# Graph network kernel: four one-hot buffers for two, later running sums, and the second normalisation inside the node network

**Trace summary.** The page is one execution under the profiler, slowest core; times in us unless marked ns, Lnnn a source line. Parts: engine busy times, 40 slices in busy tenths (PEclk is TensorE's granted clock), DMA queues, the critical chain, the costliest instruction groups (busy, mean ns, idle before and its releaser), DMA issues. The chain is left out here.

```text
span 7112.4 us, 211486 instructions
## 1 busy us (share of the span) xinstructions
PE 5593.9 (79%) x85008; PEld 3672.8 (52%) x85008; DVE 4268.5 (60%) x12554; ACT 714.0 (10%) x1689; POOL 1697.3 (24%) x1739
## 2 busy tenths in 40 slices
PE   1356555555555556479999999999999999999998
PEld 1345444444444445346455565656555565656564
DVE  6455555555555557376666666666666666666665
ACT  0122222222222223000000000000000000000000
POOL 4555555555555552500000000000000000000000
PEclk9866667666666667689999999999999999999999
DMA  4322222222222222135555555555555555555555
GB/s 115 75 71 79 71 75 75 79 71 76 74 79 71 77 75 94 27 145 188 206 192 192 206 190 204 192 199 188 204 192 199 200 189 202 193 199 190 199 193 173
DMA packets 442864, 1016.61 MB, mean 143 GB/s; under 512 B 253162, under 2 KB 371914, under 8 KB 387354
## 3 DMA queue, kind: packets, MB, share of 16 engines
q1 hardware_dynamic: 386938, 968.76, 38.7%
q0 software_dynamic: 54944, 33.96, 2.9%
HBM read 838.78 MB, written 176.58 MB: 143 GB/s over the span
## 5 line engine op out<-in xcount | busy, mean ns | idle before, releaser
L1819 PE MATMUL banks_fast<-count_units_fast,feature_parts_fast 128*32 128x512 fp8e3 x70608 | 3826.0, 379 | 51.5 <-DVE count_units_fast L1714 46.9
L1819 PEld LDWEIGHTS banks_fast<-count_units_fast,feature_parts_fast 128*32 128x32 bf16 x70608 | 2159.7, 97 | 1694.7 <-issue 57.7
L1713 DVE TENSOR_SCALAR count_units_fast<-packed_ring_fast 128x512 int32<-128x512 int32 x2949 | 1256.7, 426 | 1429.1 <-PE banks_fast L1819 1389.0
L142 POOL DMA_INDIRECT rows_fast<-row_table,idx_fast x1456 | 1408.4, 967 | 1031.8 <-ACT count_stage_fast L1282 604.9
L1714 DVE TENSOR_SCALAR count_units_fast<-packed_ring_fast 128x512 int32<-128x512 int32 x2949 | 1238.5, 420 | 0.0
L1378 PE MATMUL banks_fast<-w1a_b1a_fast,turn_fast 49*128 49x96 f32 x3136 | 394.3, 391 | 934.4 <-ACT turn_fast L1287 620.2
L1226 DVE TENSOR_SCALAR window_place_hot_fast<-iota_wide_fast,local_keys_fast,target_weight_fast 128x196 bf16<-128x196 f16 x3136 | 937.9, 345 | 0.0
L1378 PEld LDWEIGHTS banks_fast<-w1a_b1a_fast,turn_fast 49*128 49x128 f32 x3136 | 311.0, 274 | 1043.0 <-issue 666.5
L1343 PE MATMUL banks_fast<-window_place_hot_fast,window_src_hot_fast 128*128 128x196 bf16 x3136 | 731.4, 328 | 28.9 <-DVE window_place_hot_fast L1226 24.9
L1349 PE MATMUL banks_fast<-window_place_hot_fast,window_src_hot_fast 128*128 128x196 bf16 x3136 | 712.0, 321 | 1.8 <-issue 1.6
L1222 DVE TENSOR_TENSOR window_src_hot_fast<-iota_by_windows_fast,window_keys_fast 128x1024 bf16<-128x1024 bf16 x392 | 269.8, 688 | 532.8 <-remote 414.6
(11 more groups left out here) (278 smaller groups left out, 1686.5 us busy)
## 6 DMA issues: line engine op xcount, KB each, us to landing
packed_ring_fast<-edge_counts SPq DMA_DIRECT2D x422, 1792.0 KB, 7.3
edge_counts<-count_stage_fast SPq DMA_DIRECT2D x100, 784.0 KB
running_sums<-run_sums_fast SPq DMA_DIRECT2D x100, 768.0 KB
rows_fast<-row_table,idx_fast POOLq DMA_INDIRECT x1456
rows_fast<-attrs_padded SPq DMA_DIRECT2D x98, 128.0 KB
attrs_padded<-in_edge_attr SPq DMA_DIRECT2D x1, 12500.0 KB
rows_fast<-row_table,src_ends_fast POOLq DMA_INDIRECT x112
row_table<-h_nodes_fast SPq DMA_DIRECT2D x1, 1568.0 KB, 5.2
```

The source lines that it names most:

```text
L142: pool.indirect_dma_start(out=self.rows[:, r, c, 0:DN], out_offset=None, in_=b.dram.table, in_offset=bass.IndirectOffsetOnAxis(ap=idx[:, c ...
L1713: nc.vector.tensor_scalar(to[..., 0:P // 8], of, NIBBLES, None, ALU.bitwise_and)
L1819: last = nc.tensor.matmul(b.banks[at:at + DN, SWEEP[m % 2], 0:COLS], parts[:, side, j, k * DN:(k + 1) * DN], of_strip.bitcast(FP8), start= ...
```

**Starting point.**

| what | value |
|---|---|
| time, median of 3 | 7094.46 us (7093.25 to 7094.91) |
| the profiled execution | 7113.91 us, span 7112.4 us |
| TensorE busy | 5593.9 us (79%) |
| VectorE busy | 4268.5 us (60%) |
| ScalarE busy | 714.0 us (10%) |
| GpSimd busy | 1697.3 us (24%) |
| DMA | 1016.61 MB, mean 143 GB/s |

**Reference program.**

```python
h = relu(layernorm(x))
m = relu(concat([h[src], edge_attr], 1) @ w1a + b1a) @ w1b + b1b     # 96 wide, one per edge
agg = segment_sum(m, dst) / max(count(dst), 1)[:, None]
x = x + relu(concat([h, agg], 1) @ w2a + b2a) @ w2b + b2b
h = relu(layernorm(x)); f = h
for _ in range(10):
    f = f * out_deg(src)[:, None] ** -0.5
    f = segment_sum(f[src], dst) * in_deg(dst)[:, None] ** -0.5
    f = 0.9 * f + 0.1 * h
return x + f
```

**Patch.** The one-hot buffers hold four quarters in place of two. The running sums of the group before are made in the second and third quarter in place of the first and second. The indices of a group's gathers are copied one group later, and GpSimd waits accordingly. The arithmetic on the out-degrees moves from the end of the edge loop to the node network, behind two carry tiles, so that the carry matmuls have two inputs in turn. The second normalisation, the product with the out-degree factor and the split into three parts are made there too, for two node groups at a time, and the whole-array forms of them are removed. To make room, the array of parts is allocated for the whole kernel, and early scratch tiles, the byte stage and the gathered last rows lie in it.

```diff
+        part_hot = sb("window_src_hot", [P, Q, P, QW], BF16)
         iota_by_windows = sb("iota_by_windows", [P, P, QW], BF16)
-        place_hot = sb("window_place_hot", [P, 2, QW, WC], BF16)
-        stage = sb("count_stage", [P, SLOTS, J, P // 2], U8)
+        place_hot = sb("window_place_hot", [P, Q, QW, WC], BF16)
+        stage = spare[:, 0:SLOTS * J * P // 8].bitcast(U8).rearrange("p (s j c) -> p s j c", s=SLOTS, j=J)
...
-                pool.wait_ge(indexed, g + 1)
+                pool.wait_ge(indexed, g + 2)
...
                         dve.wait_ge(hot_used, g * (WG // 2) + (q + 1) * (QW // 2))
                         if q == Q // 2:
-                            nc.vector.tensor_copy(idx[:, r, :], edges.src[:, bass.ds((g + AHEAD_GROUPS) * G, G)]).then_inc(indexed, 1)
-                        nc.vector.tensor_tensor(part_hot[:, q % 2, :, :], iota_by_windows[:, :, :],
+                            nc.vector.tensor_copy(idx[:, r - 1 if r else AHEAD_GROUPS - 1, :], edges.src[:, bass.ds((g + AHEAD_GROUPS - 1) * G, G)]).then_inc(indexed, 1)
+                        nc.vector.tensor_tensor(part_hot[:, q, :, :], iota_by_windows[:, :, :],
                                                 keys[:, s * WG + q * QW:s * WG + (q + 1) * QW].unsqueeze(1).broadcast_to([P, P, QW]), ALU.is_equal)
                         for w in range(QW):
                             at = s * WG + q * QW + w
-                            nc.vector.tensor_scalar(place_hot[:, q % 2, w, :], iota_w[:, :], local[:, at:at + 1],
+                            nc.vector.tensor_scalar(place_hot[:, q, w, :], iota_w[:, :], local[:, at:at + 1],
                                                     weight[:, at:at + 1], ALU.is_equal, ALU.mult).then_inc(hot, 1)
-                            if q * QW + w < G:
-                                add_run(1 - s, g, q * QW + w)
+                            if 0 <= q * QW + w - QW < G:
+                                add_run(1 - s, g, q * QW + w - QW)
...
-            nc.vector.tensor_scalar(out_int[:, 1, :], out_int[:, 1, :], 4, None, ALU.logical_shift_right).then_inc(tailed, 1)
-            dve.wait_ge(tailed, 3)
...
-            pe.sem_inc(hot_used, SLOTS * (QW // 2))
+            pe.sem_inc(hot_used, Q * (QW // 2))
...
-                        m = (r // (QW // 2)) % 2
+                        m = r // (QW // 2)
...
+            spread_tail(0)
+            spread_tail(1)
+            nc.vector.tensor_scalar(out_int[:, 1, :], out_int[:, 1, :], 4, None, ALU.logical_shift_right).then_inc(out_read, 1)
+            dve.wait_ge(out_read, 1)
+            nc.vector.tensor_scalar(low_int[:, :, :], out_int[:, :, :], int(HIGH) - 1, None, ALU.bitwise_and).then_inc(out_read, 1)
+            nc.vector.tensor_scalar(out_int[:, :, :], out_int[:, :, :], 8, None, ALU.logical_shift_right).then_inc(out_read, 1)
+            dve.wait_ge(out_read, 3)
...
+            inverse_root(nc, dve, b.src_norm[:, :], b.out_cap[:, :], out_term[:, :], out_read, 13)
+
+            for third in range(DH // DN):
...
+            def normalise(k):
+
+                at, before = slice(k * NORM_TILES, (k + 1) * NORM_TILES), k * NORM_STEPS
+                xs, hs, fs = x[:, at, :], h[:, at, :], f[:, at, :]
+                dve.wait_ge(out_added, 2 * (k + 1))
+                nc.vector.tensor_reduce(mean[:, :], xs, AX.X, ALU.add).then_inc(normed, 1)
+                dve.wait_ge(normed, before + 1)
+                nc.vector.tensor_scalar(mean[:, :], mean[:, :], 1.0 / DN, None, ALU.mult).then_inc(normed, 1)
+                dve.wait_ge(normed, before + 2)
+                nc.vector.tensor_tensor(hs, xs, mean[:, :].unsqueeze(2).broadcast_to([P, NORM_TILES, DN]), ALU.subtract).then_inc(normed, 1)
+                dve.wait_ge(normed, before + 3)
+                nc.vector.tensor_tensor(fs, hs, hs, ALU.mult).then_inc(normed, 1)
+                dve.wait_ge(normed, before + 4)
+                nc.vector.tensor_reduce(var[:, :], fs, AX.X, ALU.add).then_inc(normed, 1)
+                dve.wait_ge(normed, before + 5)
+                nc.vector.tensor_scalar(var[:, :], var[:, :], 1.0 / DN, EPS, ALU.mult, ALU.add).then_inc(normed, 1)
+                dve.wait_ge(rooted, k + 1)
+                inverse_root(nc, dve, mean[:, :], var[:, :], term[:, :], normed, before + 6)
+                nc.vector.tensor_tensor(hs, hs, mean[:, :].unsqueeze(2).broadcast_to([P, NORM_TILES, DN]), ALU.mult).then_inc(normed, 1)
+                dve.wait_ge(normed, before + 12)
+                nc.vector.tensor_scalar(hs, hs, 0.0, None, ALU.max).then_inc(normed, 1)
+                dve.wait_ge(normed, before + 13)
+                nc.vector.tensor_tensor(fs, hs, b.src_norm[:, at].unsqueeze(2).broadcast_to([P, NORM_TILES, DN]), ALU.mult).then_inc(normed, 1)
+                for part in range(SPLITS):
+                    to = parts[:, 0, at, part * DN:(part + 1) * DN]
+                    dve.wait_ge(normed, before + 14 + 2 * part)
+                    nc.vector.tensor_copy(to, fs).then_inc(normed, 1)
+                    if part < SPLITS - 1:
+                        dve.wait_ge(normed, before + 15 + 2 * part)
+                        nc.vector.tensor_tensor(fs, fs, to, ALU.subtract).then_inc(normed, 1)
+                dve.wait_ge(normed, before + NORM_STEPS)
+
+            for g in range(GROUPS + SKEW):
                 if g < GROUPS:
                     form(g)
-                if g >= 2:
-                    add(g - 2)
+                if g >= SKEW:
+                    add(g - SKEW)
+                    if (g - SKEW) % 2:
+                        normalise((g - SKEW) // 2)
...
+                if g >= SKEW and (g - SKEW) % 2:
+                    k = (g - SKEW) // 2
+                    act.wait_ge(normed, k * NORM_STEPS + 6)
+                    nc.scalar.sqrt(mean[:, :], var[:, :]).then_inc(rooted, 1)
+                if g < GROUPS:
+                    rectify(g)
...
-            nc.vector.tensor_tensor(per_node(b.f[:, :]), per_node(b.h[:, :]), spread_over(b.src_norm[:, :]), ALU.mult).then_inc(prepared, 1)
-            for k in range(SPLITS):
-                dve.wait_ge(prepared, BASE + 2 * k)
-                part = parts[:, 0, :, k * DN:(k + 1) * DN]
-                nc.vector.tensor_copy(part, per_node(b.f[:, :])).then_inc(prepared, 1)
-                if k < SPLITS - 1:
-                    dve.wait_ge(prepared, BASE + 1 + 2 * k)
-                    nc.vector.tensor_tensor(per_node(b.f[:, :]), per_node(b.f[:, :]), part, ALU.subtract).then_inc(prepared, 1)
...
-        layer_norm_relu(nc, b, "mid")
-        propagate(nc, b)
+            nodes_of_runs(nc, b, edges, agg_tile, cont, last_row, tail, out_int, counted_edges, crowded, parts)
+        propagate(nc, b, parts)
```

More of the change, by code:

```diff
@@ L42 @@
 SLOTS = 2
+SPLITS = 3
+WF = SPLITS * DN
 AHEAD_GROUPS = 7
@@ L422, in _, with sorted_degrees @@
             last.then_inc(summed, 1)
-def sorted_degrees(nc, b, edges, ins, overfull, ahead, loads):
+def sorted_degrees(nc, b, edges, ins, overfull, ahead, loads, spare):
     PIECES, ROUNDS, TOP = 4, 4, 8
@@ L441, in sorted_degrees @@
         zero_rows = sb("zero_rows", [P, (EP - E) * DE // 64])
-        low, high = sb("end_low", [P, T], I32), sb("end_high", [P, T], I32)
+        low, high = spare[:, 0:T].bitcast(I32), spare[:, T:2 * T].bitcast(I32)
         position = sb("position", [P, T], I32)
-        node, ends, key = sb("node", [P, T]), sb("run_ends", [P, T]), sb("key", [P, T])
+        node, ends, key = spare[:, 2 * T:3 * T], spare[:, 3 * T:4 * T], sb("key", [P, T])
         top = sb("top", [P, LIST])
@@ L882, in _, with prepare_sorted @@
             sp.wait_ge(stored, 32)
-def prepare_sorted(nc, b, edges, ins, kept, ahead):
+def prepare_sorted(nc, b, edges, ins, kept, ahead, spare):
     same, cont, last_row, window_row, unsorted, overfull = kept
@@ L897, in prepare_sorted @@
         keys = sb("keys", [P, T, 2])
-        window = sb("dst_window", [P, T], I32)
-        inner = sb("dst_in_window", [P, T], I32)
+        window, inner = spare[:, 0:T].bitcast(I32), spare[:, T:2 * T].bitcast(I32)
         window_f, inner_f = sb("dst_window_f", [P, T]), sb("dst_in_window_f", [P, T])
@@ L1013, in _, with messages_and_counts @@
             last.then_inc(summed, 1)
-def messages_and_counts(nc, b, edges, same, window_row, tail, counted_edges, crowded, ahead):
+def messages_and_counts(nc, b, edges, same, window_row, tail, out_int, ahead, spare):
     Q = 4
@@ L1037, in messages_and_counts @@
         first_act = sb("first_act", [P, 1])
-        hot, hot_used, counted, count_read, local_made, filled, keys_pointed, keys_turned, tailed, rooted, all_summed = (
+        hot, hot_used, counted, count_read, local_made, filled, keys_pointed, keys_turned, tailed, all_summed = (
             sem("window_hot"), sem("window_hot_used"), sem("window_counted"), sem("counts_read"), sem("keys_local"), sem("loop_filled"),
-            sem("keys_pointed"), sem("keys_turned"), sem("tail_kept"), sem("out_rooted"), sem("all_summed"))
```

(88 more changed lines are left out.)

**Effect.** The edit cost 4.5% of the run time.

The changed kernel takes 7419.8 us (median of 8, 7394.85 to 7430.91) against 7096.1 us: ratio 1.0454 [1.0442, 1.0467], 324 us slower. The profiled execution spans 7431.8 us (before 7112.4).

What follows compares the result with a forecast made beforehand. While gathers run, the prediction saw no engine full and remote stalls hitting the engines in turn; near the loop's end VectorE alone sets the pace. It summed 7094 - 150 + 13, about 6957 us, and predicted 6960 us, range 6800 to 7085 us.

Steps and rivals of the forecast that it cites:

- 800 us for 30 groups: Edge loop: 480 row gathers, sixteen to a group, take 800 us, so a group takes 26.7 us.
- The 150 us for four buffers: Edge loop: about half of VectorE's 343.8 us remote idle leaves the path, about 170 us, taken as 150 us.
- The node stage was forecast 13 us slower: Node stage: 50 us of added pair work, less 22 us and 15 us saved, loses about 13 us.
- nothing would run beside the gathers: Node stage: work beside the gathers will hardly happen, as the first output is added only at 2991.77, after them.
- The work for a pair of node groups: Node stage: about twenty small operations per pair, estimated at 7 us a pair, 50 us for seven.
- Removing the separate block: After the node gathers: the second normalisation leaves its own block, 3051.27 to 3073.69, saving 22 us.
- The degree arithmetic: End of the edge loop: moving this arithmetic away saves perhaps 15 us.
- The splitting: After the second normalisation: mostly hidden, because the first counts open only at 3095.67, after a wait for their transfer.
- The stated way to lose: Edge loop: remote stalls stop all engines together, buffers cover nothing, node stage adds 13 us or more; about 7110 us; slower 0.12.
- the premise that stalls hit the engines in turn: Edge loop: stalls hit engines in turn, so four quarters let VectorE work through another's stall or cover its own.

**Why the prediction was wrong.**

**The main cause.** The change copies the gather indices one group later. GpSimd's gathers wait for that copy, and when it comes, many of the count reads of ScalarE by which they are paced are done: the first gather of a group started when five reads had begun before and when nine had in the changed kernel, and the paced gathers ask for the 7th to the 13th. So most of the pauses of 3 to 4 us that split sixteen gathers into rows of ten and six are lost, and during a row of 20 us the other engines get little done. With the late copy alone the kernel before took 7608.88 us instead of 7098.75 us; with the early copy put back into the changed kernel it took 7145.41 us instead of 7419.8 us; with the late copy kept and only the pacing moved half a group, 7133.86 us, although its gathers started as late; and the kernel before without any pacing took 7572.51 us. The first two runs name the copy, the last two name the missing pauses.

What a row of gathers holds up is what the others get from TensorE. With the late copy alone, ScalarE's count reads began 0.12 us after the end of the matmul they waited for when it ended outside a row, and a median of 4.1 us, at most 19.9 us, after it when it ended inside one. The ends of matmuls are modelled in the profile, so whether the matmul itself is late or only the word of its end is not shown, nor why gathers delay it.

**The step that failed: the index copy was not in the sum at all.** The prediction took the edge loop as 800 us for 30 groups and asked only what the buffers would do to stalls. The diff shows GpSimd's wait moved from one index copy to the next, and in the kernel the pacing waits stand right beside it. The trace of before showed that ScalarE's count reads ended 522.0 us of GpSimd's idle time between 600 and 2900 us:

```profile
L142 POOL DMA_INDIRECT rows_fast<-row_table,idx_fast x1255 | 1215.8, 969 | 875.7 <-ACT count_stage_fast L1282 522.0 <-issue 350.8 <-PE banks_fast L1360 2.0
```

That is the wait which the change largely took away. The copy was worth 281 us of the loop: from ScalarE's first count read to the copy of the last sums the loop took 2917.4 us in the changed kernel and 2636.2 us with only the early copy put back.

**The 150 us for four buffers were not there.** The prediction halved VectorE's remote idle time before its one-hots, 343.8 us. With the early copy and four buffers that idle time did go, from 263.9 to 6.2 us over 1600 us of the loop. But VectorE then stood at the next gates: the key copy that opens every pair of groups and the first running sum of a group both wait until ScalarE has written all ReLU results of the group before. Their idle time went from 290.0 to 521.0 us and from 2.0 to 179.2 us. The loop did not get shorter; in the profiles it took 2636.2 us instead of 2612.4 us. Idle time in front of one instruction is a gain only if the next wait of the same engine ends earlier too. Only beside the late copy did the rest of the change soften the loss: with two buffers and early sums the late copy gave 7608.88 us and left GpSimd less than 1 us of waits for count reads in 1600 us, the whole change gave 7419.8 us and left 118.9 us of them (before 397.7 us).

**The node stage was forecast 13 us slower, and is about 26 us slower.** The direction was right, and so was the point that nothing would run beside the gathers: the first normalisation started 14 us after the last of them had ended. Three terms were mis-sized. The work for a pair of node groups was put at 7 us and took 8.75 us, seven times 61 us. Removing the separate block gave the 22.4 us that were counted; the two together make 39 us, and the stage itself grew by 41 us. The degree arithmetic was to save perhaps 15 us at the loop's end and saved 4.5 us: from the copy of the last sums to the first node gather it is 4.6 us instead of 9.1 us. The splitting was put at nothing, as mostly hidden, but the way into the ten steps got shorter by 10.1 us without it (from their first instruction to the first opened counts 11.9 instead of 22.0 us). 41 - 4.5 - 10.1 makes about 26 us. The run with the early copy lost 46.7 us by the medians; the rest, about 20 us, fits its loop, which was 24 us longer in the profiles.

**The stated way to lose was half right.** The prediction named one way to end slower: it said that the stalls might stop all engines together, so that buffers cover nothing, and gave about 7110 us. That, and not the premise that stalls hit the engines in turn, is what the traces show: in a row of gathers of the kernel with the late copy alone TensorE, VectorE and ScalarE all stood for 7 us, and VectorE and ScalarE went on within 0.1 us of each other, 3 us after the last gather. With the early copy put back, so that the buffers, the sums and the node stage are what differs from before, the time was 7145.41 us. But the stated way left the stalls as long as they were, where the change made them longer: ScalarE's remote idle time before its count reads went from 606.1 to 758.2 us in 1600 us, although it did 415 reads instead of 468. A group was also slightly longer before than the prediction had it, 27.4 us instead of 26.7 us, as the 480 instructions that it counted as gathers included some key fetches.

**What to carry to other kernels.**

When a producer of indices or addresses is moved, follow the engine that waits for it through all its other waits: a wait that was satisfied last may have been pacing it, and once another wait comes later, the pacing is gone without a line of it being touched. Here rows of at most eleven gathers with pauses of 3 to 4 us made a group of 27.4 us, and the same gathers in rows of sixteen one of 32.4 to 32.9 us. Extra buffers pay only if no later wait of the same engine holds it to the same point; look for the next gate in its program order before booking the idle time. Work "beside" a stretch of gathers is beside it only if its inputs exist before the gathers end.

**What the runs showed of the hardware.**

Not expected was how steep the effect of an unbroken row of indirect gathers is. The same gathers of 0.94 us cost 27.4 us a group in rows of ten and six, and 32.4 us in one row of sixteen; within a row of 19.8 us ScalarE was busy 2.17 us. The node stage may show it too: in its 130 us of gathers VectorE stood for 65.85 us in one wait, which ended 1.7 us after the last gather (before 58.16 us, 11.5 us after it). The trace calls such waits "remote" and names no releaser, but ScalarE's count reads wait for matmuls of TensorE, and in the kernel with the late copy alone what came from TensorE was up to 19.9 us late inside a row and 0.12 us outside. Why was not tested and stays open.

The Trainium skill, page "SBUF — State Buffer", section "SBUF: two separate sides", says that VectorE, in some of its instructions, and GpSimd lock each other out of a port pair they share, while TensorE and ScalarE wait for nobody there. The trace speaks against such a lock as the whole cause, since in the row of 19.8 us ScalarE was held as well as VectorE, both went on within 0.1 us of each other, and both had been waiting for TensorE; but no run isolates it.
